# A perceiver block of two layers: ternary experts turned to tokens on partitions, a Tanh router, encoder attention by halves of heads, a last tile added by VectorE, and warm-up matmuls placed anew

### Which function is being tuned?

```python
# encoder attention (16 heads of 8): plain softmax plus a bias that is added after it
att = jnp.einsum('nqd,nkd->nqk', qm, km)
att = jax.nn.softmax(att, axis=-1)
att_out = jnp.einsum('nqk,nkd->nqd', att + batch_pos, vm)
...
# ternary experts: 8 experts of 256, and a shared one
def _bit_quant(W):
    scale = jnp.clip(jnp.mean(jnp.abs(W), axis=-1, keepdims=True), 1e-05, None)
    w_q = jnp.clip(jnp.round(W / scale), -1.0, 1.0) * scale
    return W + jax.lax.stop_gradient(w_q - W)
```

### What was edited?

- Ternary experts: the hidden layer is computed with the 64 tokens on partitions, two halves of 64 rows at once (`w1q` is the moving side, up to 512 columns), where before every 128x128 block of `w1T` was loaded and 64 columns of tokens moved. Silu comes from ScalarE's table instead of Tanh and a VectorE product. VectorE multiplies the result by a 0/1 mark for the chosen experts, TensorE transposes it back, and all experts add up in one bank `g_y`; at the end VectorE scales by the router's normaliser. The shared expert's part is scaled ahead by its inverse.
- Router: weights come from Tanh of half logits (e^x = (1 + t)/(1 - t)), next to the choice of experts, which is made on the logits themselves.
- Encoder attention: scores, maxima, exponentials and their transposes go by halves of the heads over four banks; half of the values' transpose goes behind the maxima; the product with the position bias (`e_r`) and its transpose go behind `e_o`.
- Last tile of the first cross-attention: low parts in two halves of 256 columns, products into `ps_s` banks of their own, and VectorE adds them to `oc`, which ScalarE had copied after the tile before.
- Softplus's table is loaded behind the first two sets of bias, no longer in the tile loop; slots of the scaling steps of the ternary weights are moved and one is gone; `keep_warm` counts are changed in seven places, and in `centred_turn` it has 256 columns.

```diff
@@ -55,12 +55,11 @@
 TERNARY = {13: [("sum", 0)], 14: [("sum", 1)], 15: [("sum", 2)], 16: [("scale", 0), ("sum", 3)],
            30: [("sum", 4)], 31: [("sum", 5)], 32: [("scale", 1)], 33: [("round", 0)],
            48: [("clip", 0)], 50: [("round", 1)], 55: [("clip", 1)],
-           51: [("centre", 0)], 52: [("centre", 1)], 56: [("centre", 2)], 59: [("centre", 3)],
-           57: [("scaled", 0)], 58: [("scaled", 1)], 60: [("scaled", 2)], 61: [("scaled", 3)], 63: [("scaled", 4)], 64: [("scaled", 5)]}
+           51: [("scaled", 0)], 52: [("centre", 0)], 56: [("centre", 1)], 59: [("centre", 2)], 62: [("centre", 3)],
+           57: [("scaled", 1)], 58: [("scaled", 2)], 60: [("scaled", 3)], 61: [("scaled", 4)], 63: [("scaled", 5)]}
 TERNARY.update({21 + j: [("divide", 3 * j + i) for i in range(3)] for j in range(6)})
...
                 values_wait_done(eng, n - 3)
+            if n == TILES:
+                for j, done in enumerate((s_low, s_pl[low_engine(n)])):
+                    c = slice(2 * P * j, 2 * P * j + 2 * P)
+                    eng.tensor_tensor(probl[:, n % 3, c], prob[:, n % 3, c], probh[:, n % 3, c].bitcast(F32), ALU.subtract).then_inc(done, 1)
+                return
             eng.tensor_tensor(probl[:, n % 3, :], prob[:, n % 3, :], probh[:, n % 3, :].bitcast(F32),
...
                 if name == "y":
-                    pe.wait_ge(s_oc, k + 1 + (i if k == NQ - 1 else 0))
+                    pe.wait_ge(*((s_oc, k + 1) if k < NQ - 1 else (s_all, i + 1)))
                 if name == "mT":
...
                 k, i = place(n)
-                low_wait_done(pe, n)
+                if n < TILES:
+                    low_wait_done(pe, n)
                 if k == 0 and i % 4 == 0:
                     pe.wait_ge(k_split, (i // 4 + 1) % 5 + 1)
                 if i == 0 and k:
                     pe.wait_ge(s_oc, k)
-                first, stop = i in (0, CT), i in (CT - 1, CT)
+                if n == TILES:
+                    pe.wait_ge(s_exp, TILES)
+                    for j, sums in enumerate(last_sums):
+                        c = slice(2 * P * j, 2 * P * j + 2 * P)
+                        if j == 0:
+                            pe.wait_ge(s_low, 1)
+                        else:
+                            low_wait_done(pe, n)
+                        ph, pl = probh[:, n % 3, c], probl[:, n % 3, c]
+                        mm(sums[:, 0:2 * P], xh[:, i, :], pl, True, False)
+                        mm(sums[:, 0:2 * P], xl[:, i, :], ph, False, False)
+                        mm(sums[:, 0:2 * P], xh[:, i, :], ph, False, True).then_inc(s_last, 1)
+                    return
+                first, stop = i in (0, CT), i in (CT - 1, CT) or n == TILES - 1
                 o = ps_o[:, :]
                 if i == CT:
                     o = mx_of(("lv", k, 0))[:, :]
...
 
-            def keep_warm(n):
+            def keep_warm(n, columns=512):
 
                 for _ in range(n):
-                    mm(ps_o[:, :], warm[:, 0:P], warm[:, :])
+                    mm(ps_o[:, 0:columns], warm[:, 0:P], warm[:, 0:columns])
 
             pe.wait_ge(c_pool, 1)
-            keep_warm(9)
-            for step in LATENT_STEPS[:6]:
+            keep_warm(11)
+            for step in LATENT_STEPS[:4]:
+                mx_step(step)
+            for step in LATENT_STEPS[4:6]:
+                keep_warm(1)
                 mx_step(step)
             keep_warm(8)
...
                 mm(tl[:, 0:R], row, ident[0:R, 0:R], True, False)
-                keep_warm(1)
+                keep_warm(1, 256)
                 pe.wait_ge(ln_mean, DEFERRED.index(which) + 1)
                 full(mm(tl[:, 0:R], lmv[0:R, 0:1].to_broadcast([R, P]), negident[:, :], False, True))
 
...
             turn(1, 2)
-            keep_warm(3)
+            keep_warm(5)
             pe.wait_ge(h_ready, 1)
             full(pe.transpose(start("a_hT")[:, 0:P], h, ident))
             keep_warm(2)
...
 
-            pe.wait_ge(c_stack, 1)
+            pe.wait_ge(c_neg, 1)
+            keep_warm(2)
             centred_turn("f_hT", own, "a_proj", LN_F)
             keep_warm(1)
             pe.wait_ge(read["f_hT"], 1)
...
 
-            keep_warm(1)
+            keep_warm(3)
...
@@ -916,8 +940,6 @@
             centred_turn("e_hT", own, "x_o1", LN_E)
             keep_warm(1)
             pe.wait_ge(read["e_hT"], 1)
-            keep_warm(2)
-            pe.wait_ge(read["e_hT"], 1)
             full(mm(start("e_qkv")[0:R, 0:3 * P], hT[:, 0:R], wT[:, 4:7, :].rearrange("p s c -> p (s c)")))
             turn(6, 7)
             keep_warm(2)
...
@@ -927,44 +949,54 @@
             keep_warm(1)
             pe.wait_ge(e_q, 1)
             pe.wait_ge(e_k, 1)
-            for i in range(2):
-                start(f"e_s{i}")
-            for n4 in range(4):
+            for half_of_heads in range(2):
                 for g in range(RG):
-                    rows, positions = slice(32 * g, 32 * g + 32), slice(P * n4, P * n4 + P)
-                    last = mm(bank(f"e_s{g}")[:, positions], W1[rows, positions], W1[rows, 512 + P * n4:512 + P * n4 + P])
-                    if n4 == 3:
-                        full(last)
-            pe.wait_ge(e_vt, 1)
+                    start(f"e_s{2 * half_of_heads + g}")
+                for n in range(2):
+                    n4 = 2 * half_of_heads + n
+                    for g in range(RG):
+                        rows, positions = slice(32 * g, 32 * g + 32), slice(P * n4, P * n4 + P)
+                        last = mm(bank(f"e_s{2 * half_of_heads + g}")[:, P * n:P * n + P], W1[rows, positions],
+                                  W1[rows, 512 + P * n4:512 + P * n4 + P])
+                        if n == 1:
+                            full(last)
+            turn(10, 11)
+            turn(11, 12)
+
+            def probabilities_turned(name, first, end):
+                tl = start(name)
+                for j in range(first, end):
+                    last = pe.transpose(tl[:, P * (j - first):P * (j - first) + P], W0[:, P * j:P * j + P], ident)
+                full(last)
+
+            pe.wait_ge(e_att, 2)
+            probabilities_turned("e_p0", 0, 4)
+            pe.wait_ge(e_vt, 2)
             tl = start("e_v")
             for n4 in range(4):
                 last = pe.transpose(tl[:, R * n4:R * n4 + R], W1[0:R, 1024 + P * n4:1024 + P * n4 + P], ident[0:R, 0:R])
             full(last)
-            turn(10, 11)
-            turn(11, 12)
+            pe.wait_ge(e_att, 3)
+            probabilities_turned("e_p1", 4, 6)
+            pe.wait_ge(e_att, 4)
+            probabilities_turned("e_p2", 6, 8)
+            tl = start("e_o")
+            pe.wait_ge(read["e_v"], 1)
             for i in range(2):
-                pe.wait_ge(e_att, 1 + 2 * i)
-                tl = start(f"e_p{i}")
-                for j in range(4):
-                    c = P * (4 * i + j)
-                    last = pe.transpose(tl[:, P * j:P * j + P], W0[:, c:c + P], ident)
-                full(last)
-                if i == 0:
-                    pe.wait_ge(read["e_v"], 1)
-                    tl = start("e_r")
-                    for n4 in range(4):
-                        for g in range(RG):
-                            last = mm(tl[32 * g:32 * g + 32, P * n4:P * n4 + P], vk[:, n4, 32 * g:32 * g + 32], relB[:, 4 * g + n4, :])
-                    full(last)
-            tl = start("e_o")
-            for i in range(2):
-                pe.wait_ge(read[f"e_p{i}"], 1)
+                pe.wait_ge(read[("e_p0", "e_p1")[i]], 1)
+                if i == 1:
+                    pe.wait_ge(read["e_p2"], 1)
                 for n in range(2):
                     for g in range(RG):
                         n4, c = 2 * i + n, 4 * i + 2 * g + n
                         last = mm(tl[32 * g:32 * g + 32, P * n4:P * n4 + P], vk[:, n4, 32 * g:32 * g + 32], W2[:, 1024 + P * c:1024 + P * c + P])
             full(last)
-            keep_warm(6)
+            tl = start("e_r")
+            for n4 in range(4):
+                for g in range(RG):
+                    last = mm(tl[32 * g:32 * g + 32, P * n4:P * n4 + P], vk[:, n4, 32 * g:32 * g + 32], relB[:, 4 * g + n4, :])
+            full(last)
+            keep_warm(3)
             pe.wait_ge(e_out, 1)
             full(pe.transpose(start("e_oT")[:, 0:R], o128[0:R, :], ident[0:R, 0:R]))
...
             tl_wait_done(pe, setup_fill("w2T", 4))
-            for i in range(3):
+            for i in (0, 2, 1):
                 tl = start(f"g_h{i}")
-                for j in range(8 * i, min(8 * i + 8, FE)):
-                    last = mm(tl[:, R * (j - 8 * i):R * (j - 8 * i) + R], w1T[:, j, :], hT[:, 0:R])
+                for half in range(2):
+                    if i == 2:
+                        last = mm(tl[R * half:R * half + R, 0:P], hT[:, 0:R], w1T[:, 2 * E + half, :])
+                    else:
+                        c = 512 * (2 * i + half)
```

(207 more changed lines are left out.)

14 lines of the change are left out of this document (3 added, 11 removed).

### What did one profiled run look like?

How to read it: one execution, slowest core, us unless ns; L and a number is a source line. 1 busy time by engine, 2 the same in 40 slices (tenths; PEclk the granted TensorE clock), 3 DMA queues, 4 the chain that set the end, 5 groups by cost and what they waited for, 6 DMA issues and landing times.

```text
span 218.0 us, 3906 instructions; the slowest of 8 cores (216.6 to 218.0 us)
## 1 busy us (share of the span) xinstructions
PE 202.9 (93%) x1317; PEld 152.7 (70%) x1325; DVE 166.4 (76%) x444; ACT 146.1 (67%) x276; POOL 67.5 (31%) x91
## 2 busy tenths in 40 slices
PE   6799988999999999999999999999889889888994
PEld 2367667688778888787888788888654556575593
DVE  2688959658899789899799899898664647775554
ACT  3538647986779879999789799697715554263230
POOL 4152993399840266420456400000010200000200
PEclk9799999999999999999999999999999999999999
DMA  5999935000000000000093000000120000000000
GB/s 78 304 254 205 279 143 192 5 2 0 0 3 0 2 0 3 2 0 0 9 307 95 0 2 3 2 0 0 29 82 0 3 2 0 3 0 3 0 0 6
DMA packets 7090, 10.99 MB, mean 50 GB/s; under 512 B 768, under 2 KB 4512, under 8 KB 6944
## 3 DMA queue, kind: packets, MB, share of 16 engines
q1 hardware_dynamic: 6640, 10.38, 17.0%
q10 hardware_dynamic: 432, 0.38, 0.7%
HBM read 10.72 MB, written 0.03 MB: 49 GB/s over the span
## 4 chain that ended last, share of the span: by engine, by line
PE 77%; DVE 8%; ACT 5%; issue 4%; POOL 4%; DMA 2%; POOLq 0%; ACTq 0%; DVEq 0%
PE ps_s L521 24%; PE ps_o L521 23%; PE mx L521 21%; PE setup L521 6%; DMA cols<-in_cols 2%; POOL probl L447 1%; ACT wvo L1048 1%; PE setup L572 1%; ACT prob L1100 1%; DVE probl L447 1%; ACT probh L1106 1%; POOL lrs L1802 1%; ACT arena L1224 0%; DVE w2q L1296 0%; DVE junk L1383 0%
## 5 line engine op out<-in xcount | busy, mean ns | idle before, releaser
L1100 ACT ACTIVATE prob<-ps_s,maskb 128x512 f32<-128x512 f32 x68 | 46.9, 690 | 6.3 <-PE ps_s L521 4.6
L1106 ACT CAST probh<-prob 128x512 fp32r<-128x512 f32 x68 | 42.2, 620 | 10.2 <-PE ps_o L521 8.1
L1383 DVE CUSTOM_DVE_ANT_0 junk<-mx,maskrow 128x512 bf16<-128x512 f32 x64 | 41.8, 688 | 7.9 <-PE mx L521 7.8
L447 POOL TENSOR_TENSOR probl<-prob,probh 128x512 fp32r<-128x512 f32 x25 | 32.6, 1310 | 22.8 <-ACT probh L1106 22.8
L447 DVE TENSOR_TENSOR probl<-prob,probh 128x512 fp32r<-128x512 f32 x43 | 31.1, 727 | 3.5 <-ACT probh L1106 3.0
L521 PE MATMUL ps_s<-Ql,xTh 128*128 128x512 f32 x68 | 27.4, 403 | 0.6 <-ACT prob L1100 0.4
L521 PE MATMUL mx<-xTh,Qh 128*128 128x512 f32 (+1 forms) x80 | 26.4, 391 | 0.6 <-DVE mxs L1383 0.4
L521 PE MATMUL ps_s<-Qh,xTl 128*128 128x512 f32 x68 | 26.8, 394 | 0.0
L521 PE MATMUL ps_s<-Qh,xTh 128*128 128x512 f32 x68 | 26.8, 394 | 0.0
L521 PE MATMUL ps_o<-probl,xh 128*128 128x512 f32 x64 | 26.1, 409 | 0.6 <-POOL probl L447 0.4
L521 PE MATMUL ps_o<-probh,xl 128*128 128x512 f32 x64 | 25.1, 393 | 0.0
(11 more groups left out here) (344 smaller groups left out, 350.3 us busy)
## 6 DMA issues: line engine op xcount, KB each, us to landing
w2q<-in_w SPq DMA_DIRECT2D x1, 1152.0 KB, 13.4
xf<-in_ctx SPq DMA_DIRECT2D x2, 512.0 KB, 8.1
xf<-in_ctxT SPq DMA_DIRECT2D x1, 1024.0 KB, 5.4
wkT<-in_ctx SPq DMA_DIRECT2D x1, 1024.0 KB, 7.1
wsq<-in_squares SPq DMA_DIRECT2D x1, 652.0 KB, 11.2
prob<-in_swiglu_out SPq DMA_DIRECT2D x1, 576.0 KB, 4.3
arena<-in_Wkv SPq DMA_DIRECT2D x1, 512.0 KB, 11.1
arena<-in_Wout SPq DMA_DIRECT2D x1, 512.0 KB, 12.4
```

The costliest lines, as they stand in the source:

```text
L447: eng.tensor_tensor(probl[:, n % 3, :], prob[:, n % 3, :], probh[:, n % 3, :].bitcast(F32), ALU.subtract).then_inc(s_pl[low_engine(n)], 1)
L1100: act.activation(prob[:, n % 3, :], ps_s[n % 2][:, :], ACT.Exp, bias=maskb[:, i:i + 1]).then_inc(s_exp, 1)
L1106: act.copy(probh[:, n % 3, :], prob[:, n % 3, :]).then_inc(s_ph, 1)
L1383: mx_done(dve.tensor_tensor_reduce(junk[:, MX_NUMBER[step] % MXB, :], mx[:, :], maskrow[:, 512 * c:512 * c + 512], 1.0, -3.0e38, ALU.add, ...
```

### How fast was the old version?

| | before |
|---|---|
| time, median of 3 runs | 221.74 us |
| the profiled execution | 219.87 us |
| its span, slowest core | 218.0 us (all cores 216.6 to 218.0) |
| PE busy | 202.9 us (93%) |
| DVE busy | 166.4 us (76%) |
| ACT busy | 146.1 us (67%) |
| chain that ended last, share of the span | PE 77%, DVE 8%, ACT 5%, issue 4%, POOL 4%, DMA 2% |
| last tile's exponential starts | 153.65 us |
| encoder's Q, K, V product starts | 188.47 us |
| encoder's output transposed (L1647) | 199.28 us |
| ternary router's product starts | 207.37 us |
| output's DMA issued | 215.73 us |

### What did the forecast say?

Behind the last tile the kernel was taken as one serial chain, each microsecond counting in full; 0.5 + 0.2 + 1.3 + 1.5 + 0.2 = 3.7 us gave 218.0 us; predicted 218.1, range 216.6 to 220.2.

### What happened to the run time?

Change in run time: -2.5%.

The kernel after takes 215.78 us, the median of 4 runs (215.43 to 216.56), against 221.58 us for the kernel before beside it (220.53 to 222.16): a ratio of 0.9748, 95% interval 0.9702 to 0.9794, so 5.6 us less (4.6 to 6.6). The forecast was 218.1, with 216.6 as its low end.

The account below looks back on a forecast made before the run.

Parts of the forecast that it names:

- The last tile: Last tile: sums copied while it is in work, half-width low parts and products, a 0.4 us addition; gain 0.5 us.
- Centred turns: Transposes with a filling of 256 columns instead of 512: three released about 0.1 us earlier each, gain 0.2 us.
- Encoder: Encoder: two of three fillings go, 0.5 us; attention by halves some 1.5 us earlier, bias part gives 0.7 back; 1.3 us.
- Ternary experts: Ternary stage: tokens on partitions; laid end to end in VectorE's order, last addition ends at 214.2 instead of 215.70; 1.5 us.
- The start: Kernel start: two more fillings delay nothing by over 0.2 us, may bring the clock up sooner; 0 to 0.5, say 0.2.
- The way to slower: Encoder onward: fewer fillings let TensorE's clock fall, 10 us of chain double in parts, end at 223 us; slower 0.04.

### Why was the prediction wrong?

The direction was right, the size was not: the forecast added up 3.7 us and named 218.1 us, from 221.74, and the kernel gained 5.6 us by its ratio (4.6 to 6.6). When the kernel after was run again on another chip, with four products of the ternary stage left out that proved to cost nothing, it gained 5.0 us (ratio 0.9772, 0.9738 to 0.9806).

A core is called low below when its mean granted clock over the span is at most 0.992, and at full clock otherwise.

**The measured gain has three parts.** First, 2.8 us of the serial tail behind the last tile, read between the two traces. Second, 0.5 us in the tile loop as the traces have it, from an op of GpSimd that went away; with that op alone left out of the kernel before, cores at full clock took 0.68 us less, and 0.57 with the start's fillings changed as well. These two are on every core: the mean span of cores at full clock fell from 216.6 to 213.3 us, 3.3 us, and from 216.9 to 213.5 in the repetition. Third, the clock: in the kernel before one core or another ran with TensorE's granted clock low for a few microseconds, and the time is that of the slowest of eight. Of 272 cores in 34 executions 45 were low, in 27 of the executions; of 80 cores of the kernel after and its repetition none was. Of the 4.7 us between the medians in the repetition (220.77 and 216.09), 3.4 are on every core and the other 1.3 are put down to this. The executions of the kernel before on the other chip bear the size out: the 7 without a low core have a median of 219.06 us, the 16 with one 220.37.

The three parts make 4.7 us, and 221.74 less 4.7 is 217.0, inside the forecast's range of 216.6 to 220.2. What carried the result out of it is about 1 us more in the first measurement, where the kernel before took 221.58 us; it took 220.30 and 220.77 on the two other occasions. The clocks of those four executions are not known, the intervals of the two ratios overlap, and no run gives that microsecond a cause: it stays open.

**The last tile** (sums copied while it is in work, then a VectorE addition): forecast 0.5, read 0.60. Right.

**Centred turns** (a small transpose whose row mean is taken off by a second product, with a filling of half the width between the two): forecast 0.2, read 0.32, 0.10 to 0.12 at each of three. Right.

**Encoder** (two fillings less, attention by halves, bias part put behind): forecast 1.3, read 0.55 and 0.66, 1.21 in all. Right. The heads' output is ready for its transpose 1.40 us sooner behind the Q, K, V product (9.41 against 10.81 us), and 0.7 us is given back, which is the second transpose of 0.71 us between the heads' product and the last addition.

**Ternary experts**: forecast 1.5, read 0.70. The forecast laid VectorE's operations end to end, as if it never waited, and this step failed. It had the last addition end 6.83 us behind the start of the router's product (207.37 to 214.2); it ended 7.63 us behind it (203.82 to 211.45), 0.80 later. VectorE is not busy end to end: it waits 0.49 us for the last transposes, which stand behind two sets of products in TensorE's order (its copy starts at 209.35 us), and 0.94 us from that copy to the first addition, for the last products. The third of those transposes also needs VectorE's gating of the shared expert, which ends at 208.80 us, just ahead of them (208.81), so VectorE's chain and TensorE's order meet there, and no run parts the two. With four products left out between those transposes and the last products the stage took the same 6.90 us, so it is not the amount of TensorE's work behind them either, but the path from the last transposes through copy and last products.

**The start** (two more fillings at first and one ahead of each of two later steps: "0 to 0.5 us, say 0.2") was the term sized far too small: it priced the fillings as if every core had the same start, and only the start. The clock was worth about 1.3 us in all, of which the fillings of two places show 0.8 below. A full-clock core gains nothing from more fillings at the start: with them alone in the kernel before such cores had a span of 216.63 us, without them 216.59. What fillings change is how often a core is low. With the old fillings put back in two places of the kernel after, the start and the wait ahead of self-attention (3 for 5), 12 cores of 48 were low, with the new ones 0 of 48 on the same chip, at 216.89 against 216.09 us. New fillings at the start alone, in the kernel before, gave 5 low cores of 80 against 26 of 184 and a time that could not be told from before (ratio 0.9988, 0.9948 to 1.0028). The second place still had 3 fillings there, and the slowest core stood at 0.66 of the clock from 160 to 165 us. A low core is 1.7 us longer on average (218.31 against 216.59 in the kernel before). Whether the fillings changed elsewhere have a part in the clock was not tried.

This agrees with the Trainium skill, "TensorE: Matmul & The Clock Gate", section "What's actually happening": the throttled state is the default, activity releases it, and the chip's watching does not start with the kernel, so that the same program finds another phase each time. The traces agree as far as they go: two cores of one execution of the kernel before ran the same first fillings, and one was granted the full clock through 5 to 15 us while the other had 0.80 and 0.86. That it is the phase which parts them no run here shows.

**What was missed**: the GpSimd op that builds the stacked identity (0.33 us, plus the wait that chains it to the op before) is gone, and the prediction has no term for it; GpSimd is busy for only 31% of the span. But just then it had two low parts to make, for which TensorE waits. With only that op left out of the kernel before, full-clock cores took 0.68 us less and TensorE's wait at 59.6 us was gone.

**The way to slower** (fewer fillings in encoder and experts let the clock fall to its lower level there) did not come: TensorE's granted clock is 1.00 from 180 to 208 us on all eight cores of the kernel after.

### What carries over to other kernels?

When the time is that of the slowest of eight cores, read the clock and the span of every core in every execution before pricing a start. A filling that gives an ordinary core nothing can still move the median by keeping the odd core up (0.8 us here, 216.89 to 216.09), and fillings at one place were not enough while a second place was left as it was. Price what a change takes off a quiet engine by what that engine does next, not by its share of the span. In a stage where work alternates between engines, lay out each engine's order and the waits between them: here VectorE's order without its waits put the end 0.8 us too early.

### What did the runs show that was not expected?

- The clock's column reads 1.00 in the first 5 us of every core, though the nine fillings of 512 columns there are about 0.4 us apart. On core 0 of the kernel before eight of the same fillings later take 1.89 us, and 3.13 us on its low core. With the old fillings put back in both places of the kernel after, one core's column read 1.00 through 5 to 15 us, while its eight fillings took 3.62 us and its span was 216.3 us against about 213 for its ordinary neighbours. Up to its first change the column says nothing; the durations do. The kernel before, timeline of core 0, TensorE:

```profile
1.47 3.50 PE L521 MATMUL ps_o<-warm 128*128 128x512 bf16 x9 [1.47 <-POOL warm L1762]
...
8.41 1.89 PE L521 MATMUL ps_o<-warm 128*128 128x512 bf16 x8
```

- An op of 0.33 us on GpSimd cost the kernel 0.68. Besides the delay, the first of the two low parts behind it took 1.74 us, where the median of GpSimd's 25 on that core is 1.29; the two took 2.99 us together, but 1.29 and 1.35 us with the op left out. Why the first ran longer was not tried. The kernel before, GpSimd's low parts on core 0 (ns, least, median and most):

```profile
L447 POOL TENSOR_TENSOR probl<-prob,probh x25: 1278/1292/1736, 39.1 to 122.9; 128x512 fp32r<-128x512 f32 x25
```

- Four products in TensorE's order, near the end of a stage in which it is busy for 6.44 of 6.90 us, could be left out for nothing.
